# Graph layers that multiply by the neighbour weights before they gather over the adjacency

**Profiler page.** How to read it: one execution, slowest core, us unless ns; L and a number is a source line. 1 busy time by engine, 2 the same in 40 slices (tenths; PEclk the granted TensorE clock), 3 DMA queues, 4 the chain that set the end, 5 groups by cost and what they waited for, 6 DMA issues and landing times.

```text
span 1939.8 us, 28973 instructions
## 1 busy us (share of the span) xinstructions
PE 1899.0 (98%) x8737; PEld 1529.7 (79%) x8737; DVE 1566.9 (81%) x2072; ACT 591.2 (30%) x679; POOL 726.7 (37%) x331
## 2 busy tenths in 40 slices
PE   6999989999999999999999999999999999999999
PEld 6887777777777777777777777777777777777777
DVE  7665778988888888888888888888888888888886
ACT  3242236232322322232322322323222323232321
POOL 2025444433333333333333333333333333333330
PEclk8999989999999999999999999999999999999999
DMA  5021211322222222222222222222222222222211
GB/s 170 23 57 37 82 44 53 99 83 79 82 80 83 79 86 86 77 85 86 86 86 86 79 83 79 83 78 84 86 84 78 86 86 86 86 85 77 85 56 48
DMA packets 46926, 153.46 MB, mean 79 GB/s; under 512 B 5505, under 2 KB 5630, under 8 KB 46517
## 3 DMA queue, kind: packets, MB, share of 16 engines
q1 hardware_dynamic: 46900, 153.13, 24.2%
HBM read 151.83 MB, written 1.28 MB: 79 GB/s over the span
## 4 chain that ended last, share of the span: by engine, by line
PE 93%; DVE 3%; ACT 1%; issue 1%; DMA 1%; POOL 0%; DVEq 0%; SPq 0%; ACTq 0%
PE psum L1406 30%; PE psum L1405 29%; PE psum L1407 29%; PE psum L1466 2%; PE psum L1620 2%; DMA xm<-x 1%; PE psum L1427 1%; DVE bn L1002 0%; DVE h L1266 0%; DVE h L1269 0%; DVE h L1255 0%; DVE work L1272 0%; DVE h L1012 0%; DVE h L1323 0%; ACT h L944 0%
## 5 line engine op out<-in xcount | busy, mean ns | idle before, releaser
L1353 DVE SCALAR_TENSOR_TENSOR h<-psum,attn,h 125x512 f32<-125x512 f32 x819 | 605.8, 747 | 234.5 <-PE psum L1407 224.1
L1405 PE MATMUL psum<-w_hi,r_hi 128*125 128x512 f32 x1606 | 635.6, 396 | 4.2 <-DVE h L1353 2.7
L1406 PE MATMUL psum<-w_hi,r_lo 128*125 128x512 f32 x1606 | 636.9, 397 | 0.0
L1407 PE MATMUL psum<-w_lo,r_hi 128*125 128x512 f32 x1606 | 635.7, 396 | 0.0
L668 POOL TENSOR_TENSOR t_all<-raw 128x1024 f32<-128x1024 f32 x126 | 304.2, 2414 | 793.3 <-DVE unit_lo L977 670.4
L1405 PEld LDWEIGHTS psum<-w_hi,r_hi 128*125 128x125 f32 x1606 | 299.4, 186 | 82.1 <-DVE h L1353 3.6
L1406 PEld LDWEIGHTS psum<-w_hi,r_lo 128*125 128x125 f32 x1606 | 298.6, 186 | 75.3
L1407 PEld LDWEIGHTS psum<-w_lo,r_hi 128*125 128x125 f32 x1606 | 298.4, 186 | 74.9
L1406 PE MATMUL psum<-unit_hi,r_lo 128*125 128x512 f32 x882 | 350.3, 397 | 0.0
L1405 PE MATMUL psum<-unit_hi,r_hi 128*125 128x512 f32 x882 | 349.5, 396 | 0.0
L1407 PE MATMUL psum<-unit_lo,r_hi 128*125 128x512 f32 x882 | 348.0, 395 | 0.0
(11 more groups left out here) (199 smaller groups left out, 1249.7 us busy)
## 6 DMA issues: line engine op xcount, KB each, us to landing
raw<-L_ffn_value_weight SPq DMA_DIRECT2D x252, 512.0 KB, 3.7
raw<-L_mix_w_qkv SPq DMA_DIRECT2D x3, 1024.0 KB, 12.8
raw<-L_gnn_Wr_t SPq DMA_DIRECT2D x3, 1024.0 KB, 12.7
raw<-L_gnn_Wl_t SPq DMA_DIRECT2D x3, 1024.0 KB, 6.6
raw<-L_ffn_value_weight SPq DMA_DIRECT2D x2, 1024.0 KB, 4.7
xm<-x SPq DMA_DIRECT2D x1, 1250.0 KB
h<-x SPq DMA_DIRECT2D x1, 1120.0 KB
out<-xm SPq DMA_DIRECT2D x5, 224.0 KB
```

The source lines that it names most:

```text
L1353: dve.scalar_tensor_tensor(out=h[:, t, :], in0=bank_at(PAIR_BANK[name])[0:TP, :], scalar=weight(p, kind, t), in1=h[:, t, :], op0=ALU.mult, ...
L1405: pe.matmul(dest, lhs[0], rhs[0], start=start, stop=False, **more)
L1406: pe.matmul(dest, lhs[1], rhs[0], start=False, stop=False, **more)
L1407: return pe.matmul(dest, lhs[0], rhs[1], start=False, stop=stop, **more)
```

**Old kernel.**

| | before |
|---|---|
| time, median of 3 runs | 1939.07 us (1937.36 to 1940.43) |
| the profiled execution | 1941.65 us |
| its span | 1939.8 us |
| TensorE matmul busy | 1899.0 us, 98% |
| VectorE busy | 1566.9 us, 81% |
| ScalarE busy | 591.2 us, 30% |
| GpSimd busy | 726.7 us, 37% |

**Task.**

```python
def _sage_conv(h, src, dst, Wl, bl, Wr):
    msg = h[src]
    s = jax.ops.segment_sum(msg, dst, num_segments=N_NODES)
    cnt = jax.ops.segment_sum(jnp.ones((src.shape[0], 1), h.dtype), dst, num_segments=N_NODES)
    agg = s / jnp.maximum(cnt, 1.0)
    return agg @ Wl.T + bl + h @ Wr.T
...
for Wl, bl, Wr, g, b in params:
    h = residual + _sage_conv(h, src, dst, Wl, bl, Wr)
    h = _layer_norm(h, g, b)
    h = _prelu(h, a_prelu)
    residual = h
...
x = x + graph(xn) + attention(xn)
x = x + experts(_layernorm(x))
```

**Modification.** Each layer multiplies the turned h by the neighbour weights first (`neighbour_job`, jobs "pL"), the result is split from PSUM into rows (`p_hi` on ScalarE, `p_lo` on VectorE), and the adjacency then gathers the split rows into the layer's five banks (`gather_tile`). The split of h itself and the split of the sums are dropped. The jobs of the layers use three banks (5, 6, 7) in turn, not two. Split weights have a third home beside the two, in the space that held the sums, and the order of the weight stages and of their splits is changed. The diff, cut to its core:

```diff
+    def stage_l(l):
+        return 4 + 2 * l
     def stage_r(l):
-        return 4 + 2 * l
-    def stage_l(l):
         return 5 + 2 * l
+    def w_slot(s):
+        return s % 2 if s < 4 or s == stage_out else (s - 4) % 3
...
-    graph_jobs = [("zR", 0, i) for i in range(T)]
+    graph_jobs = [(name, 0, i) for i in range(T) for name in ("pL", "zR")]
     for l in range(1, LAYERS):
-        graph_jobs += [("hT", l, 0), ("hT", l, 1), ("zR", l, 0), ("zR", l, 1), ("hT", l, 2), ("zR", l, 2),
-                       ("hT", l, 3), ("hT", l, 4), ("zR", l, 3), ("zR", l, 4)]
-    graph_jobs += [("x2T", i) for i in range(T)] + [("d", 1)]
-    take(graph_jobs, (6, 7))
+        graph_jobs += [("hT", l, 0), ("hT", l, 1), ("pL", l, 0), ("zR", l, 0), ("hT", l, 2), ("pL", l, 1),
+                       ("zR", l, 1), ("hT", l, 3), ("pL", l, 2), ("zR", l, 2), ("hT", l, 4), ("pL", l, 3),
+                       ("zR", l, 3), ("pL", l, 4), ("zR", l, 4)]
+    take(graph_jobs, (5, 6, 7))
+    take([("x2T", i) for i in range(T)] + [("d", 1)], (6, 7))
...
-    SUMS = [((0,), slice(0, SA)), ((1,), slice(0, SA)), ((0, 1), slice(SA, TT)),
-            ((2,), slice(0, SA)), ((3,), slice(0, SA)), ((2, 3), slice(SA, TT))]
...
-    LAYER_STEPS = [("add", 0), ("stats", 0), ("add", 1), ("stats", 1), ("norm", 0), ("add", 2), ("norm", 1),
-                   ("add", 3), ("add", 4), ("hT", 0), ("stats", 2), ("hT", 1), ("stats", 3), ("norm", 2),
-                   ("zR", 0), ("stats", 4), ("norm", 3), ("zR", 1), ("hT", 2), ("norm", 4), ("zR", 2),
-                   ("hT", 3), ("hT", 4)]
+    LAYER_STEPS = [("add", 0), ("stats", 0), ("norm", 0), ("add", 1), ("stats", 1), ("hT", 0), ("norm", 1),
+                   ("add", 2), ("stats", 2), ("hT", 1), ("norm", 2), ("pL", 0), ("add", 3), ("stats", 3),
+                   ("zR", 0), ("hT", 2), ("norm", 3), ("pL", 1), ("add", 4), ("stats", 4), ("zR", 1),
+                   ("hT", 3), ("norm", 4), ("pL", 2), ("zR", 2), ("hT", 4), ("pL", 3), ("zR", 3),
+                   ("pL", 4), ("zR", 4)]
...
+        split_w.append([a[:, 0:K * D].rearrange("p (k n) -> p k n", k=K) for a in R[0]])
...
+            load_stage(5)
             sp.wait_ge(bank_full, after("qT", T - 1))
             sp.dma_start(xm, x.rearrange("(t p) n -> p t n", p=TP)).then_inc(x_again, 16)
-            for s in range(5, 8):
+            for s in range(6, 8):
                 load_stage(s)
             for l in range(2, LAYERS):
...
             pool.wait_ge(x_again, 16)
-            mixed(0)
-            mixed(1)
-            h_lo(0, 0)
-            h_lo(0, 1)
-            mixed(2)
-            for i in range(2, T):
-                h_lo(0, i)
-            mixed(3)
-            mixed(4)
-            split_stage(stage_l(0))
+            for i in range(T):
+                mixed(i)
+            split_stage(stage_l(1))
             for l in range(1, LAYERS):
+                split_stage(stage_r(l))
                 pool.wait_ge(layer_rows_loaded[l % 2], 48 * (l // 2 + 1))
-                split_stage(stage_r(l))
-                for step, i in LAYER_STEPS:
-                    if step == "norm":
-                        h_lo(l, i)
-                    elif step == "hT":
-                        h_bias(l, i)
-                split_stage(stage_l(l))
+                for i in range(T):
+                    h_bias(l, i)
+                split_stage(stage_l(l + 1))
+            split_stage(PRE + 1)
...
+            def wait_slot_free(s):
+                if s == stage_l(1):
+                    act.wait_ge(bank_full, after("mo", T - 1))
+                    return
+                held = s - 2 if s < 6 else s - 3
+                last = {stage_k: ("kTb", J - 1), stage_v: ("v", T - 1), stage_q: ("q", T - 1),
+                        stage_o: ("cw", J - 1)}
+                last |= {stage_l(l): ("pL", l, T - 1) for l in range(LAYERS)}
+                last |= {stage_r(l): ("zR", l, T - 1) for l in range(LAYERS)}
+                act.wait_ge(bank_full, after(*last[held]))
...
-            for i in range(T - 1):
+            for i in range(T):
                 mo_rms(i)
-            act.wait_ge(bank_full, after("mo", T - 1))
-            for i in range(T):
-                h_hi(0, i)
-            mo_rms(T - 1)
-            split_stage(stage_l(0))
+            p_hi(0, 0)
+            split_stage(stage_l(1))
+            for i in range(1, T):
+                p_hi(0, i)
...
-                for n, (chunks, at) in enumerate(SUMS):
-                    act.wait_ge(sums_full, len(SUMS) * l + n + 1)
-                    act.activation(sum_part(s_c[0], n), sum_psum(n), ACT.Copy).then_inc(sums_hi, 1)
                 last = l == LAYERS - 1
+                split_stage(stage_r(l + 1))
...
+                    elif step == "pL":
+                        p_hi(l + 1, i)
...
-                    if (step, i) == ("norm2", 2):
-                        split_stage(PRE + 1)
-                if not last:
-                    split_stage(stage_l(l + 1))
+                    if (step, i) == ("hT", 4):
+                        split_stage(stage_l(l + 2))
...
+            def p_lo(l, i):
+                lo_of(("pL", l, i), p_r, bank("pL", l, i)[0:TP, :], lambda a: a[:, i, :])
             dve.wait_ge(layer_rows_loaded[0], 48)
-            for i in range(3):
+            for i in range(T):
+                p_lo(0, i)
                 root_product(0, i)
+            dve.wait_ge(xm_ready, T)
...
-            def sum_source(l, i):
-                pe.wait_ge(h_split, T * l + i + 1)
-                if i == T - 1:
-                    with pe.If(has_low != 0):
-                        for j in range(T):
-                            for n, (chunks, at) in enumerate(SUMS):
-                                for c, m in enumerate(chunks):
-                                    width = at.stop - at.start
-                                    pe.matmul(sum_bank(n)[:, c * width:(c + 1) * width], h_r[0][:, j, block_cols(m)],
-                                              adj[1][:, j, at], start=False, stop=False, skip_group_check=True)
-                for n, (chunks, at) in enumerate(SUMS):
-                    for c, m in enumerate(chunks):
-                        width = at.stop - at.start
-                        for part in range(2):
-                            ins = pe.matmul(sum_bank(n)[:, c * width:(c + 1) * width], h_r[part][:, i, block_cols(m)],
-                                            adj[0][:, i, at], start=i == 0 and c == 0 and part == 0,
-                                            stop=i == T - 1, skip_group_check=True)
-                    if i == T - 1:
-                        ins.then_inc(sums_full, 1)
...
+            def neighbour_job(l, i):
+                pe.wait_ge(bank_free, after("hT", l, i))
+                tile_product(start_job(("pL", l, i))[0:TP, :], h_c, i, weights(stage_l(l))).then_inc(bank_full, 1)
+            def gather(i, part_adj, part_p, j, start=False, stop=False):
+                return pe.matmul(layer_bank(i)[0:TP, :], adj[part_adj][:, j, i * TW:i * TW + TP],
+                                 p_r[part_p][:, j, :], start=start, stop=stop, skip_group_check=True)
+            def gather_tile(i):
+                for j in range(T):
+                    for part in range(2):
+                        if (j, part) != (0, 0):
+                            ins = gather(i, 0, part, j, stop=(j, part) == (T - 1, 1))
+                ins.then_inc(layer_full, 1)
+            pe.wait_ge(stage_split, stage_l(0) + 1)
+            neighbour_job(0, 0)
             pe.wait_ge(stage_split, stage_r(0) + 1)
             root_job(0, 0)
-            root_job(0, 1)
-            pe.wait_ge(bank_free, after("mo", T - 1))
-            for i in range(T):
-                sum_source(0, i)
-                if i == 0:
-                    root_job(0, 2)
+            for i in range(1, T):
+                neighbour_job(0, i)
+                root_job(0, i)
             for l in range(LAYERS):
-                root_job(l, 3)
-                root_job(l, 4)
-                pe.wait_ge(stage_split, stage_l(l) + 1)
-                pe.wait_ge(sums_free, len(SUMS) * (l + 1))
-                def layer_tile(i):
-                    tile_product(layer_bank(i)[0:TP, :], s_c, i, weights(stage_l(l))).then_inc(layer_full, 1)
-                for i in range(T - 1):
-                    layer_tile(i)
+                pe.wait_ge(bank_free, after("pL", l, T - 1))
+                if l > 0:
+                    pe.wait_ge(layer_free, T * l)
+                for i in range(T):
+                    gather(i, 0, 0, 0, start=True)
+                with pe.If(has_low != 0):
+                    for i in range(T):
+                        for j in range(T):
+                            gather(i, 1, 0, j)
                 if l + 1 == LAYERS:
-                    layer_tile(T - 1)
+                    for i in range(T):
+                        gather_tile(i)
                     turn_x2(0)
```

(103 more changed lines are left out.)

**Outcome.** New time over old: 1.0057, so slower.

| | time, median | interval or range |
|---|---|---|
| before | 1938.21 us (4 runs) | 1937.26 to 1940.43 |
| changed | 1950.86 us (4 runs) | 1950.61 to 1951.49 |
| ratio | 1.0057 | 95%: 1.0045 to 1.0069 |

The change makes the kernel 0.57% slower by the ratio. The two medians lie 12.65 us apart, which is 0.65% and within the ratio's interval. The two profiled executions differ by 9.9 us in span (1949.7 against 1939.8 us), or 0.51%, also within it. The top of the page of the changed kernel: span, and busy time, share and instructions of each engine.

A forecast was written before the change was run, and what follows sets the result against it. The prediction took TensorE to set the pace in the graph layers, its work not removed, so only waiting could be won. Stall 7, clock 2, sharing and contention 2, less 7 gained, gave +4 us: 1943 us, range 1933 to 1950.

The forecast's parts named there:

- The new wait: Layer 0 to 1: ScalarE splits the third layer's late-loaded neighbour weights ahead of product tiles 3 and 4, holding up TensorE.
- The stall: At the fifth root product, TensorE waits about 7 us for the PSUM bank of product 3.
- the clock: After the wait at the fifth root product, TensorE runs at a lowered clock, estimated to cost 2 us.
- Another 2 us: Added to the loss: 2 us for DMA sharing with the second weight load and VectorE contention.
- The cost of the gather: In each graph layer, 50 gather matmuls take about 11.8 us, replacing sum matmuls that cost 11.6 us.
- The gain: Waiting won, 7 us: 4 to 5 between layers 1 and 2, about 3 around layer 0 and from the moved split.
- The direction: Whole kernel: slower, by +4 us, chance 0.41; faster had 0.27 and within 0.2% had 0.32.

**Why the kernel became slower, and where the prediction missed.**

**The main cause.** The changed kernel splits the third layer's neighbour weights on ScalarE in the middle of the steps from layer 0 to layer 1. Their load is issued only after the last tile of layer 0 is normalised, behind three row loads, and lands 13.65 us after its issue. ScalarE works in order, so the halves of two product tiles wait behind the split, and TensorE, which needs the PSUM bank (the place that its matmuls write) of one of them, is idle for 8.70 us and then loses 2.47 us at the lowered clock. Issuing this load and that of the root weights behind it as soon as their buffers are free, with nothing else changed, brought the kernel from 0.57% slower to the time before (1941.0 against 1941.06 us, ratio 0.9995, interval 0.9986 to 1.0005). With only the split put later, behind these halves, the 8.70 us wait was gone as well, but the kernel still took 1947.07 us, as the split's low half on GpSimd then fell on the next normalisation.

**The new wait: right.** The prediction foresaw this chain. It put TensorE at the fifth root product some 10 us after the rows are issued and the low half's end some 17 us after. Measured from the first row load (205.91 us) they are 9.3 us (215.24) and 17.9 us (223.79). The stall, forecast at about 7 us, was 8.70 us; the clock, forecast at 2 us, took 2.47 us. Another 2 us, for the DMA shared with the second weight load and for contention on VectorE, were put into the sum without a source. The longer stall takes up 1.7 of them. The load landed 13.65 us after its issue with the second load behind it, against 12.70 us for the load in that place before, but 12.9 us when only the split was put later; so sharing is at most about 1 us of it, and VectorE showed no stretched instruction there. The cost came to 11.2 us in place of 11.

**The cost of the gather: right.** The fifty gather matmuls of a layer were put at 11.8 us, the same as the sums that they replace; at 0.232 us from start to start they take 11.6.

**The gain: the step that failed.** The prediction set 7 us of won waiting against the stall: 4 to 5 between layers 1 and 2, and 3 elsewhere. With the load issued early, which leaves the rest of the change in place, the gain by the span was 0.6 us (1939.2 against 1939.8), and by the medians none. From the first add of layer 1 to that of layer 2 the kernel before took 46.90 us and the kernel with the early load 44.85 us: 2.05 us won, not 4 to 5. The new order has waits of its own there. It turns the first tile after only three gathered tiles, before VectorE has normalised it, and the second again before its time; TensorE waits 0.55 and 1.05 us. Its two rows with the early load:

```profile
225.48 0.65 PE L1388 MATMUL psum<-ident,h 125*128 125x125 f32 x4 [0.55 <-DVE h L1232]
...
231.37 0.65 PE L1388 MATMUL psum<-ident,h 125*128 125x125 f32 x4 [1.05 <-DVE h L1232]
```

These 1.6 us are the larger part of what is missing; about 1 us more lies in no wait that the trace shows. In the stretch from layer 0 to layer 1 it is 44.87 us against 43.12, 1.75 us the other way. There the same two turns wait 0.67 and 1.06 us, and the kernel before waited 0.72 us once; that is 1.0 us of it, and the rest again lies in no wait. From layer 2 to the experts 0.9 us were won. The start of layer 0 came 0.9 us earlier too, but among the five traces with the new order it lies anywhere from 174.36 to 176.51 us, so this is no shown gain. It is 2.1 us in all up to the experts' first pair.

From there to the end the kernels with the new order took 1.5 us longer (1603.8 against 1602.3), and this is the clock. Early in the experts TensorE waits 2.1 us for VectorE, before the change and after it. In the kernel before (first three rows) the matmuls behind this wait soon lie 0.23 us apart; in the changed kernel (the other rows) eight of them lie 0.43 us apart, some 1.6 us lost, and the granted clock from 373 to 383 us is 0.84:

```profile
363.07 0.49 PE L1405 MATMUL psum<-w_hi,r_hi 128*125 128x512 f32 x1 [2.12 <-DVE h L1353]
363.40 0.40 PE L1406 MATMUL psum<-w_hi,r_lo 128*125 128x512 f32 x1
363.63 0.40 PE L1407 MATMUL psum<-w_lo,r_hi 128*125 128x512 f32 x1
...
371.41 0.50 PE L1364 MATMUL psum<-w_hi,r_hi 128*125 128x512 f32 x1 [2.11 <-DVE h L1312]
...
373.42 0.63 PE L1365 MATMUL psum<-w_hi,r_lo 128*125 128x512 f32 x1
373.85 0.63 PE L1366 MATMUL psum<-w_lo,r_hi 128*125 128x512 f32 x1
```

All five traces of the new order show this dip and the one of the kernel before does not; why is left open.

**The sum.** With the measured terms, 8.70 us of stall and 2.47 of clock less 0.6 of gain, the kernel comes out 10.6 us slower, near the 9.9 us by which the two spans differ. The predicted 1943 us stood 7.9 us below the measured median, which lies 0.9 us above the range. The direction was right; the size was off because the gain was counted as the old waits alone, 7 us, without the waits of the new order and without some 1 us per layer step that lies in no wait; after the clock's dip in the experts 0.6 us of the gain was left.

**What to carry to other kernels.**

When a step moves earlier on an engine that works in order, ask first what its input waits for, up to the queue that loads it: work behind it then waits too, and that costs where the slack was smaller than the load's landing. Issue a load when its buffer is free, ahead of any wait that only a later load in the same queue needs. And a gain from removed waits is worth only what is left after the new order's own waits are laid beside the old ones.

**What the hardware showed.**

A VectorE instruction with two operands in SBUF did not finish beside a long GpSimd instruction that reads SBUF. In five cases of layer normalisation in four kernels, the one before among them, it started while GpSimd's low half ran, or together with it, and ended 0.54 to 0.56 us after that half did. In the kernel before, where the instruction alone takes 0.75 us:

```profile
222.30 4.62 POOL L590 TENSOR_TENSOR w_lo<-raw,w_hi 128x2048 fp32r<-128x2048 f32 x1 [6.16 <-ACT w_hi L724]
...
224.36 3.10 DVE L1266 SCALAR_TENSOR_TENSOR h<-h,mean_var,layer_rows 125x512 f32<-125x512 f32 x1
```

The Trainium skill, "SBUF — State Buffer", section "Who interferes with whom", says that a VectorE instruction with two SBUF inputs contends with a GpSimd instruction that reads SBUF, because its second input comes through a read interface that the two share, and that the order of issue decides which of them blocks. The traces agree: GpSimd's instruction had started first or at the same time in each of the five cases, and a statistic with one operand was not held up (0.69 us).

The same load of 1 MB landed about 5.2 us after its issue when it stood alone in the queue, and 5.5 us when it stood ahead of three row loads of 250 KB, but 12.7 to 13.65 us behind them. Three loads of 250 KB each, each one row spread over 125 partitions, held up what followed by some 8 us.

TensorE's granted clock fell from 1.00 to 0.50, its lower level of 1.2 GHz, during the 8.70 us of idle time, and matmuls lay 0.43 us apart for some 5 us before the clock rose again. After the waits of 0.55 and 1.05 us the granted clock stayed at 1.00. After the wait of 2.1 us early in the experts it fell in the five traces with the new order and stayed at 1.00 in that of the kernel before, so the length of a wait alone did not decide it.
